# Last attention: the second batch's first expert weights scaled on GpSimd instead of ScalarE

### What is the reference?

```python
vals, idx = jax.lax.top_k(logits, TOP_K)      # TOP_K = 2 of 4 experts for a batch
# mixed weights of a batch, for each of Wq, Wk, Wv (128x128):
#   W = g_first * W_expert[first] + g_second * W_expert[second]
attn = softmax(q @ k.T * scale)               # 16 heads of 8
out = jnp.einsum('bhts,bshd->bthd', attn, v).reshape(B, T, C)
x = x + (out @ Wo + bo)
```

### What was edited?

GpSimd reads the two places of the first experts into registers itself, and scales the second batch's weights with a multiplication by a broadcast gate weight, after `wide` and before the bias. ScalarE keeps the first batch's half, and still reads both places. VectorE waits for both engines.

```diff
-            wa_made, wc_made, stored = sem("wa_made"), sem("wc_made"), sem("stored")
+            wa_made, wa_second, wc_made, stored = sem("wa_made"), sem("wa_second"), sem("wc_made"), sem("stored")
...
                 if out_bias is not None:
                     for u, s in at(i, r, 1):
                         wait(pool, xhat_made, u + 1)
+                if moe:
+                    for u, s in at(i, r, 0):
+                        _, first_at = nc.values_load_multi_w_load_instructions(
+                            moe["at"][0:1, 0, bass.ds(B2 * u, B2)], engines=(mybir.EngineType.Pool,),
+                            min_val=0, max_val=3 * 3 * P, skip_runtime_bounds_check_because=IN_RANGE)
+                        wait(pool, wc_made, u - 3)
                 for u, s in at(i, r, 3):
                     wait(pool, qk_kept, u + 1)
                     wait(pool, s_done, u - 3)
...
+                if moe:
+                    for u, s in at(i, r, 0):
+                        pool.tensor_tensor(
+                            Wa[:, s, 1, :], w_all[:, bass.ds(first_at[1], 3 * P)],
+                            moe["two"][:, 0, bass.ds(B2 * u + 1, 1)].broadcast_to([P, 3 * P]), ALU.mult
+                        ).then_inc(wa_second, 1)
...
                         act.activation(Wa[:, s, 0, :], w_all[:, bass.ds(first_at[0], 3 * P)], ACT.Copy,
-                                       scale=moe["two"][:, 0, bass.ds(B2 * u, 1)])
+                                       scale=moe["two"][:, 0, bass.ds(B2 * u, 1)]).then_inc(wa_made, 1)
...
-                if moe:
-                    for u, s in at(i, r, 0):
-                        act.activation(Wa[:, s, 1, :], w_all[:, bass.ds(first_at[1], 3 * P)], ACT.Copy,
-                                       scale=moe["two"][:, 0, bass.ds(B2 * u + 1, 1)]).then_inc(wa_made, 1)
...
                         wait(dve, wa_made, u + 1)
+                        wait(dve, wa_second, u + 1)
```

### Where does the old version spend its time?

How to read it: one execution, slowest core, us unless ns; L and a number is a source line. 1 busy time by engine, 2 the same in 40 slices (tenths; PEclk the granted TensorE clock), 3 DMA queues, 4 the chain that set the end, 5 groups by cost and what they waited for, 6 DMA issues and landing times. The chain is left out here.

```text
span 2160.4 us, 87133 instructions
## 1 busy us (share of the span) xinstructions
PE 1906.7 (88%) x32111; PEld 1451.2 (67%) x32111; DVE 1633.8 (76%) x3631; ACT 1366.5 (63%) x3729; POOL 1102.9 (51%) x1286
## 2 busy tenths in 40 slices
PE   4999987989999979999989995999993973799998
PEld 3777754657777758888866663787772431677776
DVE  5888877866777768888856677677663786599998
ACT  4777776656555546666545554567772763599997
POOL 4666632863323315555567772756775754233332
PEclk9999986999999989999999997999996555799999
DMA  4221112000000021000001110113442520000000
GB/s 118 50 49 48 48 35 58 1 9 17 13 15 13 15 59 52 0 0 0 0 25 34 33 29 15 49 60 102 143 144 74 146 71 20 2 17 15 15 15 21
DMA packets 174358, 87.98 MB, mean 41 GB/s; under 512 B 70892, under 2 KB 168840, under 8 KB 174216
## 3 DMA queue, kind: packets, MB, share of 16 engines
q1 hardware_dynamic: 161576, 62.31, 10.7%
q0 software_dynamic: 7296, 21.38, 3.4%
q10 hardware_dynamic: 5344, 2.43, 0.5%
HBM read 66.13 MB, written 19.93 MB: 40 GB/s over the span
## 5 line engine op out<-in xcount | busy, mean ns | idle before, releaser
L1453 POOL TENSOR_TENSOR L1f_hl<-L1f_h,L1f_hh 128x512 fp32r<-128x512 f32 x128 | 167.2, 1306 | 126.1 <-DVE L1f_hh L1465 125.8
L1414 ACT ACTIVATE L1f_h<-L1f_H,L1f_w_b 128x512 f32<-128x512 f32 x192 | 132.3, 690 | 103.7 <-PE L1f_H L884 99.7
L383 POOL TENSOR_TENSOR L1a_wide<-L1a_flat,head_of_row 128x512 f32<-128x512 f32 x64 | 66.6, 1041 | 199.8 <-ACT L1a_flat L579 157.3
L383 POOL TENSOR_TENSOR L3f_wide<-L3f_flat,head_of_row 128x512 f32<-128x512 f32 x64 | 66.7, 1042 | 190.2 <-PE L3f_S L451 167.8
L1465 DVE CAST L1f_hh<-L1f_h 128x512 fp32r<-128x512 f32 x192 | 128.1, 674 | 31.4 <-ACT L1f_h L1414 30.5
L605 DVE TENSOR_REDUCE L1a_mx<-L1a_S 128x16 f32<-128x1024 f32 x64 | 78.4, 1225 | 80.0 <-PE L1a_S L451 80.0
L1800 ACT ACTIVATE L2f_both_act<-L2f_both_A 128x512 f32<-128x512 f32 x114 | 68.3, 599 | 92.9 <-PE L2f_both_G L884 92.2
L1831 DVE TENSOR_TENSOR L2f_both_h<-L2f_both_G,L2f_both_act 128x512 f32<-128x512 f32 x114 | 78.2, 686 | 63.9 <-ACT L2f_both_act L1800 63.4
L383 POOL TENSOR_TENSOR L0a_wide<-L0a_flat,head_of_row 128x512 f32<-128x512 f32 x64 | 66.6, 1040 | 85.1 <-ACT L0a_xhat L592 77.5
L605 DVE TENSOR_REDUCE L0a_mx<-L0a_S 128x16 f32<-128x1024 f32 x64 | 78.4, 1225 | 39.1 <-PE L0a_S L451 39.1
L1737 POOL TENSOR_TENSOR L2f_both_hl<-L2f_both_h,L2f_both_hh 128x512 fp32r<-128x512 f32 x66 | 85.5, 1296 | 31.5 <-ACT L2f_both_hh L1805 26.7
(11 more groups left out here) (520 smaller groups left out, 6804.4 us busy)
## 6 DMA issues: line engine op xcount, KB each, us to landing
L0a_mask_raw<-mask SPq DMA_DIRECT2D x256, 32.0 KB
sorted_x<-L1f_zero SPq DMA_DIRECT2D x4, 1408.0 KB, 12.3
L2f_both_xhat<-sorted_x SPq DMA_DIRECT2D x22, 256.0 KB, 4.0
sorted_y<-L2f_both_y_out SPq DMA_DIRECT2D x22, 256.0 KB, 4.0
L0a_ctxT<-ctx_T SPq DMA_DIRECT2D x64, 64.0 KB
L1a_ctxT<-ctx_T SPq DMA_DIRECT2D x64, 64.0 KB
L1a_mask_raw<-mask SPq DMA_DIRECT2D x256, 0.1 KB
L2a_ctxT<-ctx_T SPq DMA_DIRECT2D x64, 64.0 KB
```

The source lines that it names most:

```text
L383: pool.tensor_tensor(wide[:, s], flat[:, s, :].rearrange("p (b n) -> p b n", b=B2).unsqueeze(2).broadcast_to([P, B2, 4, S]), c.head_of_row ...
L1414: act.activation(h[:, q % 3, :], psH[:, q % 2, :], ACT.Relu, bias=b1[:, q:q + 1]).then_inc(h_kept, 1)
L1453: pool.tensor_tensor(hl[:, q % 3, :], h[:, q % 3, :], hh[:, q % 3, :], ALU.subtract).then_inc(hl_pool, 1)
```

### How long did it take before?

| | before |
|---|---|
| time, median of 3 runs | 2162.78 us |
| profiled execution | 2162.14 us |
| its span | 2160.4 us |
| TensorE busy over the span | 1906.7 us (88%) |
| VectorE busy | 1633.8 us (76%) |
| ScalarE busy | 1366.5 us (63%) |
| GpSimd busy | 1102.9 us (51%) |
| mean granted TensorE clock | 0.922 of full speed |
| last stage's `wide`, GpSimd, L383 | 64 times, mean 1042 ns |
| last stage's row maximum, VectorE, L605 | 64 times, mean 1224 ns |

### What happened to the run time?

Change in run time: +0.34%.

The changed kernel takes 2170.52 us (median of 9 runs, 2169.61 to 2172.01), the kernel before 2163.47 us (median of 9 runs, 2161.64 to 2165.16). The ratio is 1.0034, with a 95% interval of 1.0023 to 1.0044: slower by about 7 us. The profiled execution took 2170.37 us, its span is 2168.7 us.

What follows compares the result with a forecast made beforehand. Equal loops of 4.37 us a step through TensorE, ScalarE and VectorE bound the last stage; 0.02 us gained over 64 steps is 1.3 us, against up to 1 us once for pipeline filling: 2161.5 us, range 2154 to 2168.

Steps and rivals of the forecast that it cites:

- the likeliest case: Whole kernel: time within 0.2% of the kernel before, chance 0.58; faster by over 0.2% had 0.27.
- the loop through TensorE, exponential and xhat: Last stage: TensorE 3.21 us, 0.04 to the exponential, 0.49 to xhat, xhat 0.48, 0.15 to the transposition: 4.37 us.
- The 0.02 us a step that the prediction took as a gain: Last stage: jitter between equal loops, up to 0.05 us a step, taken as 0.02; 1.3 us over 64 steps.
- it stays far from full: GpSimd, last stage: busy 19.4 us in 60, takes on 128x384 for under 1.04 us, result needed only in VectorE's next step.
- a register read: GpSimd's step: a read added to the new scaling piece, which itself was put under 1.04 us; no size given.
- The rival that the prediction named: GpSimd reads the weights while VectorE mixes them, stretching VectorE's step 3%, 0.13 us: 8 us in 64 steps, 2171 us.
- the chance of 0.15: Whole kernel: chance given to the change making it slower by over 0.2%.

### Why was the prediction wrong, and which part of it held?

**The forecast.** It said 2161.5 us, in 2154 to 2168 us, with a change of no more than 0.2% as the likeliest case. Measured were 2170.52 us against 2163.47 us, a ratio of 1.0034 (1.0023 to 1.0044).

**The main cause.** The loss is a collision of GpSimd with VectorE, on an engine that had hardly any slack. GpSimd's last piece of a step, the addition of the output bias, slid into VectorE's mixing of the expert weights, the one operation of VectorE's step that reads two large tensors from SBUF (its others take their large input from PSUM, where TensorE leaves its results). The mixing grew from 610 to 712 ns, twice a step, so by 0.20 us a step or 0.8 us in a turn of four steps. The turn grew by half of that, from 17.83 to 18.24 us: two of its four steps grew by 0.2 us each and two not at all, although the pair of mixings is longer in all four (1.28 to 1.43 us against 1.14). VectorE's idle time took up a part (busy 58.5 us in 60 after, 57.6 before); why just two steps absorb their meeting was not settled. One move in the changed kernel took the loss away. With GpSimd reading its registers before it waits for xhat (ScalarE's normalised x, which starts GpSimd's step) and not after it, its pieces came some 0.7 us earlier (its first piece, `wide`, 0.08 us after xhat's end in one step, where it had been 0.86) and ended before the mixing began, the mixing was back at 609 ns, and the kernel took 2164.63 us, ratio 1.0002 (0.9993 to 1.0011).

**What held: ScalarE's relief is worth nothing.** The prediction read from the timeline that ScalarE's second exponential has to wait for TensorE's transpositions, and that the loop through TensorE, exponential and xhat fills the step of 4.37 us without the scaling. (4.37 us is one of a turn's shorter steps; the mean is 4.46.) With the scaling taken from ScalarE and given to nobody, the kernel took 2163.43 us (ratio 0.9999, 0.9990 to 1.0008), and ScalarE waited 0.41 us a step for TensorE. The 0.02 us a step that the prediction took as a gain measured 0.01 (17.80 us for four steps against 17.83). An engine that is busy for 58.5 us in 60 was still not what set the step alone.

**The step that failed: "it stays far from full".** The prediction judged GpSimd by its busy time, 19.4 us in 60, and by when its result is needed, and so put the cost of its added work in the loop at nothing. The two readings were true: it came to 31.4 us, and VectorE waited for its half of the weights once, 0.9 us, while the pipeline filled. What counted was where in the step its pieces lie, and that term measured 0.10 us a step, 4.5 us in the eleven turns followed. The prediction named a register read and gave it no size; it took 0.7 us (`wide` started 0.86 us after xhat's end and not 0.16), and together with 0.83 us for the scaling it pushed the bias addition from the time in which VectorE reads PSUM into the time in which it reads SBUF twice. The rival that the prediction named was a collision like this one, at 0.13 us a step and 2171 us; measured were 0.10 us a step in the loop and 2170.52 us. It had the new scaling in mind, which reads the same weights as the mixing; what held the mixing up in the loop was the old bias addition, which reads x and the bias. So the kind of mechanism and its size were there, the piece was another, and the chance of 0.15 was too low: the trace of the kernel before shows VectorE's mixing at a fixed place of each step, and the end of GpSimd's pieces could have been laid beside it. Before the change they ended at 1985.33 (1984.88 and 0.45), and the mixing started at 1986.29, which leaves 0.96 us; 0.83 us of scaling and any register read over 0.13 us use that up.

**Not ScalarE's new order.** With GpSimd doing the added scaling into a spare buffer, and ScalarE doing its own as before the change, the kernel took 2172.03 us (ratio 1.0035, 1.0021 to 1.0049) and the mixing 711 ns. The whole loss is there without the relief; its turns are as long, 18.24 us.

**How the two hold each other up.** Three steps of the changed kernel (timeline) show three ways in which they meet:

```profile
2023.03 1.34 DVE L636 SCALAR_TENSOR_TENSOR L3f_weights_both<-L3f_w_all,L3f_w_two,L3f_weights_first 128x384 f32<-128x384 f32 x2
2023.09 0.86 POOL L406 TENSOR_TENSOR x_all<-x_all,L3f_w_bo 128x128 f32 x1
...
2031.99 1.43 DVE L636 SCALAR_TENSOR_TENSOR L3f_weights_both<-L3f_w_all,L3f_w_two,L3f_weights_first 128x384 f32<-128x384 f32 x2
2032.01 0.46 POOL L406 TENSOR_TENSOR x_all<-x_all,L3f_w_bo 128x128 f32 x1
...
2036.70 0.46 POOL L406 TENSOR_TENSOR x_all<-x_all,L3f_w_bo 128x128 f32 x1
2036.82 1.28 DVE L636 SCALAR_TENSOR_TENSOR L3f_weights_both<-L3f_w_all,L3f_w_two,L3f_weights_first 128x384 f32<-128x384 f32 x2
```

In the last two the addition keeps its 0.46 us and ends at 2032.47 and 2037.16; the pair of mixings ends at 2033.42 and 2038.10, 0.95 and 0.94 us later. With the bias addition put first in GpSimd's step, so that the scaling met the mixing instead, the pair ended 0.94 to 0.95 us after the scaling's end too (2027.13 to 2028.07, and 2022.61 to 2023.56). In these four steps, with either piece and with overlaps of 0.34 to 0.49 us, VectorE needs the same 0.94 us once GpSimd has let go; alone the pair takes 1.14 us. In the first step the order is the other way: the addition takes 0.86 us, 0.40 longer than alone, and the pair, which pays here too, ends 0.42 us after it: one mixing before the addition and one behind it. That is one engine standing still until the other's instruction is done, and not both running slower. The Trainium skill, SBUF — State Buffer, section "SBUF: two separate sides", says that of a VectorE operation with two SBUF inputs and a GpSimd operation that reads SBUF, whichever starts first gets the shared ports for the whole instruction and the other fully blocks. These rows agree in the blocking, but not quite in who comes first: in the second step the mixing's start is recorded 0.02 us before the addition's, and the mixing waits all the same, while in the first step it is 0.06 us ahead and wins. By the same rule VectorE's operations that take their large input from PSUM should be free of this, and they are: the subtraction of the maximum (`less_max`) took 1217 ns before and 1217 after, the row maximum 1225 and 1221 ns, though GpSimd's `wide` and scaling run beside them.

**What stays open.** In the two profiled executions the time from the stage's first xhat to its last grew by 5.7 us (276.7 to 282.4): 4.5 in the eleven turns of the loop, 0.8 while the pipeline fills, where the first mixing waited 0.9 us for GpSimd, and 0.4 behind the loop. The stage began 2.6 us later (1860.56 against 1857.94), in code that the change leaves alone. Runs of one and the same kernel spread over some 6 us here (2161.78 to 2167.88 in 27 runs of the kernel before), and the kernels of the four experiments, in their one profile each, began the stage 0.2 to 1.3 us later than it. Whether a part of these 2.6 us belongs to the change was not settled. So of the 7.05 us between the medians the profiles place 5.7 in the stage, and the rest is open.

### What carries over to other kernels?

Before work is moved to GpSimd, look for VectorE's operations that read two tensors from SBUF, and lay GpSimd's pieces beside them in the timeline of one step; low busy time does not say that they pass each other, and where VectorE has hardly any slack a good part of each meeting is paid, here half: 0.41 us of 0.8 in four steps. A register read belongs ahead of the wait that starts an engine's step, not behind it: ahead of it, it cost nothing here. An engine that is busy for 58.5 us in 60 is worth relieving only if the loop of waits through the others is shorter than its own queue; here it was not, and the better placement of this change only brought the kernel back to where it had been.

### What did the runs show of the hardware that was not expected?

A read of two values into GpSimd's registers delays its next piece by 0.7 us (0.86 us from xhat's end to `wide` against 0.16), nearly as much as scaling 128x384 values (0.83 us). And a VectorE instruction that has to wait for GpSimd loses less than the whole overlap: 0.29 us of 0.49 in the kernel with the bias addition first, as the pair needs 0.94 us after the hold and 1.14 us alone. That the missing 0.2 us is the instruction's own start, done while it waits, is a guess that no run tested. It would fit the step in which the mixing started 0.02 us ahead of the addition and still had to wait.
